# A Swin block and a depthwise convolution: normalisation arithmetic and padding moved from VectorE to GpSimd, ScalarE's order changed, the projection's tail in plain fp32

**Trace summary.** One profiled execution on the slowest core, in us unless ns is written; L12 is line 12 of the kernel. 1 busy time (PEld: TensorE's weight loads), 2 busy tenths in 40 slices (PEclk: granted clock), 3 DMA queues, 4 the chain that ended last, 5 costly groups with the idle time before them and its releaser, 6 DMA issues. The chain is left out here.

```text
span 1100.5 us, 37436 instructions; the slowest of 8 cores (1091.6 to 1100.5 us)
## 1 busy us (share of the span) xinstructions
PE 915.1 (83%) x15696; PEld 708.6 (64%) x15696; DVE 872.6 (79%) x2032; ACT 726.6 (66%) x1435; POOL 647.1 (59%) x725
## 2 busy tenths in 40 slices
PE   2699998999989897989989897989988997985108
PEld 1477876776767666777667666777666776763104
DVE  3356676879888998889888998889887997887870
ACT  0466665767767776777757875787767885874430
POOL 0544443567646775667756775667656775675350
PEclk9999999989989999999989998999989998997559
DMA  7300002000310003000300003000000100000010
GB/s 201 112 3 2 3 11 82 17 18 25 103 32 11 25 25 114 22 19 25 112 24 10 26 25 114 23 18 28 23 22 11 39 11 26 22 26 24 36 54 29
DMA packets 18168, 42.77 MB, mean 39 GB/s; under 512 B 2896, under 2 KB 15440, under 8 KB 17104
## 3 DMA queue, kind: packets, MB, share of 16 engines
q1 hardware_dynamic: 16400, 39.00, 10.8%
q10 hardware_dynamic: 1600, 1.37, 0.5%
HBM read 20.64 MB, written 19.73 MB: 37 GB/s over the span
## 5 line engine op out<-in xcount | busy, mean ns | idle before, releaser
L878 POOL TENSOR_TENSOR yt<-yt,prod 128x448 f32<-128x448 f32 (+1 forms) x240 | 253.2, 1055 | 200.4 <-ACT prod L745 182.2
L1167 DVE SCALAR_TENSOR_TENSOR psC<-x1m,weff,psC 128x392 f32<-128x392 f32 (+1 forms) x434 | 272.5, 628 | 7.5 <-ACT psC L721 5.4
L849 POOL TENSOR_TENSOR sT<-sT,mx 128x392 f32<-128x392 f32 x192 | 160.4, 844 | 105.3 <-DVE mx L983 102.3
L856 POOL TENSOR_TENSOR P<-P,rc 128x392 f32<-128x392 f32 x192 | 161.2, 851 | 57.9 <-DVE rc L997 56.6
L388 PE MATMUL psR<-xn,wm 128*128 128x400 f32 x384 | 169.8, 525 | 11.9 <-POOL xts L865 8.9
L388 PE MATMUL psO<-om,wm 128*128 128x392 f32 x256 | 124.2, 570 | 47.9 <-DVE ots L1004 47.1
L465 PE MATMUL psO<-PT,V 49*32 49x49 f32 x6144 | 108.8, 209 | 46.3 <-ACT PT L701 45.1
L465 PEld LDWEIGHTS psO<-PT,V 49*32 49x32 f32 x6144 | 81.9, 108 | 95.1 <-ACT PT L701 79.3
L691 ACT ACTIVATE P<-sT 128x392 f32<-128x392 f32 x192 | 102.0, 531 | 62.3 <-POOL sT L849 62.1
L976 DVE TENSOR_TENSOR sT<-psS,BM 128x392 f32<-128x392 f32 x192 | 107.4, 559 | 44.1 <-PE psS L409 42.3
L745 ACT ACTIVATE prod<-x1t,weff 128x448 f32<-128x448 f32 (+1 forms) x240 | 138.1, 625 | 0.4
(11 more groups left out here) (110 smaller groups left out, 1843.3 us busy)
## 6 DMA issues: line engine op xcount, KB each, us to landing
Xm<-in_x SPq DMA_DIRECT2D x7, 1568.0 KB, 8.1
out<-ym SPq DMA_DIRECT2D x55, 196.0 KB, 1.9
Xt<-in_x SPq DMA_DIRECT2D x16, 392.0 KB, 10.2
out<-yt SPq DMA_DIRECT2D x23, 224.0 KB, 2.2
Xm<-in_x SPq DMA_DIRECT2D x2, 784.0 KB, 11.7
out<-ym SPq DMA_DIRECT2D x7, 224.0 KB, 1.9
out<-yt SPq DMA_DIRECT2D x7, 140.0 KB, 2.6
out<-Xm SPq DMA_DIRECT2D x2, 224.0 KB, 2.0
```

Source lines behind the costliest of these rows:

```text
L849: TT(v, v, per_window(mx[:, u, :]), ALU.subtract).then_inc(centred, 1)
L856: TT(v, v, per_window(rc[:, u, :]), ALU.mult).then_inc(probs, 1)
L878: TT(acc, acc, product(q, i), ALU.add).then_inc(conv_p, 1)
L1167: v_.scalar_tensor_tensor(out=out, in0=v, scalar=weff[:, n % 2, 0, tap:tap + 1], in1=acc, op0=ALU.mult, op1=ALU.add).then_inc(conv_m, 1)
```

**Timings so far.**

| what | value |
|---|---|
| median of 3 runs | 1103.47 us (1101.96 to 1103.88) |
| time of the profiled execution | 1102.33 us |
| span of its slowest core | 1100.5 us (cores: 1091.6 to 1100.5 us) |
| granted TensorE clock, mean | 0.935 of full speed |
| busy: TensorE | 915.1 us (83%) |
| busy: VectorE | 872.6 us (79%) |
| busy: ScalarE | 726.6 us (66%) |
| busy: GpSimd | 647.1 us (59%) |
| the chain that ended last, by engine | VectorE 5%, TensorE 3% of the span |
| 100 to 145 us, no convolution yet: TensorE | busy 45.00 us, 902 matmul records (15,696 in all), clock 1.00 |

**Reference program.**

```python
# x: (64, 56, 56, 192); windows of 7 x 7, shift 3, 6 heads of 32 channels
def _gn(v, G=32, eps=1e-5):                     # group norm: mean and variance per image and group
    g = v.reshape(B_, H_, W_, G, C_ // G)
    m = jnp.mean(g, axis=(1, 2, 4), keepdims=True)
    s = jnp.var(g, axis=(1, 2, 4), keepdims=True)
    return ((g - m) / jnp.sqrt(s + eps)).reshape(v.shape)

def _L0_conv_ref(x, qkv_w, qkv_b, proj_w, proj_b, rel_table):
    xs = jnp.roll(x, (-SHIFT, -SHIFT), axis=(1, 2))
    xw = ...                                    # 64 windows of 49 tokens
    q, k, v = ...                               # xw @ qkv_w + qkv_b, q scaled
    attn = jnp.einsum('bwihd,bwjhd->bwhij', q, k) + bias[None, None] + mask[None, :, None]
    attn = jax.nn.softmax(attn, axis=-1)
    out = jnp.einsum('bwhij,bwjhd->bwihd', attn, v).reshape(B, NW, L, C)
    out = out @ proj_w + proj_b
    return jnp.roll(..., (SHIFT, SHIFT), axis=(1, 2))

x = x + _L0_conv_ref(_gn(x), ...)
x = x + _L1_conv_ref(_gn(x), ...)               # 3 x 3 convolution of each channel by itself, plus bias
```

**Modification.** The low part of the attention output (`o_lows`) is gone: the 64 tail channels are kept in fp32 and multiplied by a 64-row fp32 copy of the weights. The closing of a group norm is spread over three slots: VectorE only gathers; ScalarE copies the averages out of PSUM; GpSimd does all arithmetic after that and, for the second norm, the padding, at the end of its slot. The averages go to a free corner of another PSUM bank, and the matmul waits that went with the old place are dropped. ScalarE's order inside a slot is changed (the products come later), the convolution starts 14 slots behind in place of 12, the statistics run 11 ahead. In the end, TensorE's part of the last convolution no longer waits for VectorE's part.

```diff
-LAG_STATS, LAG_NORM, LAG_SCORES, LAG_OUT, LAG_PROJ, LAG_CONV, LAG_TAIL = -10, -1, 1, 2, 3, 12, 13
+LAG_STATS, LAG_NORM, LAG_SCORES, LAG_OUT, LAG_PROJ, LAG_CONV, LAG_TAIL = -11, -1, 1, 2, 3, 14, 14
...
         om = sb("om", [128, TOK])
...
+        wpt = sb("wpt", [TAIL, CH + TAIL])
         ym = sb("ym", [128, 2, (MAIN_STEP + 1) * WW])
...
-        drain_tail = parts(TAIL_DRAIN * TAIL_STEP, TAIL_ROWS - 2, [psR[:, 0, :], psC[:, 0, :]])
+        drain_tail = parts(TAIL_DRAIN * TAIL_STEP, TAIL_ROWS - 2, [psR[:, 0, :], psO[:, 0, :]])
...
                 c0 = NW + 128 * tl
-                mixed(psO[:, tl, 0:TOK], slice(c0, c0 + 128), om[:, :], ots[:, :], True).then_inc(proj_done, 1)
-
-            def averages(k, n, i, s, o):
+                mm(psO[:, tl, 0:TOK], wm[:, c0:c0 + 128], om[:, :], start=True, stop=False)
+                mm(psO[:, tl, 0:TOK], wpt[:, 128 * tl:128 * tl + 128], ot[:, :], start=False, stop=True).then_inc(proj_done, 1)
+
...
+            def averages(k, n, i, b):
...
-
-                pe.wait_ge(gn[k], upto(GN_DVE[k], n, (3 + k, 7 + k)[i], IMAGES - 1))
...
+                if i:
+                    pe.wait_ge(gn[k], upto(GN[k], n, 3, IMAGES - 1))
+                else:
+                    pe.wait_ge(gathered[k], upto(GATHER[k], n, GATHER[k], IMAGES - 1))
+
+                pe.wait_ge(v_out, upto(2, gidx(*b) - 1, 2))
+                pe.wait_ge(qk_out, upto(4, gidx(*b), 1))
                 for tl in range(2):
                     c0 = ST0 + 8 * k + 4 * i + tl
-                    p = psS[:, 2, c0:c0 + 1]
+                    p = psR[:, place(*b, 2), c0:c0 + 1]
...
-                last.then_inc(gn_pe[k], 1)
+                last.then_inc(averaged[k], 1)
...
-                    if closes(*e1):
-                        pe.wait_ge(gn[1], upto(GN_DVE[1], e1[0], 6, IMAGES - 1))
-                    if closes(*a1):
-                        pe.wait_ge(gn[0], upto(GN_DVE[0], a1[0], 5, IMAGES - 1))
                     transpose_probs(*o, 2)
...
-                if closes(*e1):
-                    averages(1, e1[0], 1, s, o)
-                if closes(*a1):
-                    averages(0, a1[0], 1, s, o)
...
-            pe.wait_ge(conv_m, 8 * ((IMAGES - 1) * STRIPS + MAIN_DRAIN))
+            pe.wait_ge(taken[1], 2 * IMAGES)
...
-            A(wth[:, :], wf, ACT.Copy).then_inc(w_high, 1)
+            def split_weights():
+                act.wait_ge(consts, 16 * CONSTS)
+                A(wth[:, :], wf, ACT.Copy).then_inc(w_high, 1)
+
+            def take_averages(k, n, i, b):
+
+                if live(*b):
+                    act.wait_ge(qk_done, upto(3, gidx(*b), 3))
+                act.wait_ge(averaged[k], upto(2, n, i + 1, IMAGES - 1))
+                act.wait_ge(gn[k], upto(GN[k], n - 1, GN[k], IMAGES - 1))
+                c0 = ST0 + 8 * k + 4 * i
...
                 act.wait_ge(v_done, upto(2, g - 2, 2))
-                A(tok(xts[0:64, r % 2, :]), wt(nt[:, :]), ACT.Copy).then_inc(high, 1)
...
-                A(by_pair(ots[0:64, :]), attended(1), ACT.Copy).then_inc(o_high, 1)
+                A(by_pair(ot[:, :]), attended(1), ACT.Copy).then_inc(o_high, 1)
...
-                if live(*m):
-                    normalise(*m, 0)
+                tail = streamed(*c, 2 * TAIL_DRAIN)
                 if streamed(*cm, MAIN_DRAIN):
                     first_tap(*cm)
                 if live(*m):
+                    normalise(*m, 0)
                     normalise(*m, 1)
-                if streamed(*c, 2 * TAIL_DRAIN):
-                    products(*c, c[1] % 2 * 2 + 0)
                 if live(*s):
                     exponentials(*s, 0)
+                if live(*m):
+                    split(*m)
                 if live(*b):
                     evacuate_qk(*b, 0)
+                if live(*o):
+                    evacuate_pt(*o, 0)
                 if live(*s):
                     exponentials(*s, 1)
-                if live(*o):
-                    evacuate_pt(*o, 0)
                 if live(*b):
                     evacuate_qk(*b, 1)
+                if live(*o):
+                    evacuate_pt(*o, 1)
                 if live(*s):
                     exponentials(*s, 2)
-                if live(*o):
-                    evacuate_pt(*o, 1)
+                if closes(*e1):
+                    take_averages(1, e1[0], 0, b)
+                if closes(*e2):
+                    take_averages(1, e2[0], 1, b)
+                if closes(*a1):
+                    take_averages(0, a1[0], 0, b)
+                if closes(*a2):
+                    take_averages(0, a2[0], 1, b)
                 if live(*b):
                     evacuate_qk(*b, 2)
                 if live(*o):
                     evacuate_pt(*o, 2)
-                if live(*m):
-                    split(*m)
-                if streamed(*c, 2 * TAIL_DRAIN):
-                    products(*c, c[1] % 2 * 2 + 1)
+                if tail:
+                    products(*c, c[1] % 2 * 2 + 0)
                 if live(*b):
                     evacuate_v(*b, 0)
                 if live(*o):
...
                 if live(*b):
                     evacuate_v(*b, 1)
+                if tail:
+                    products(*c, c[1] % 2 * 2 + 1)
...
+            def second_moments(k, n):
+
+                pool.wait_ge(taken[k], upto(2, n, 1, IMAGES - 1))
+                TT(dv[:, k, :], mv[:, k, :, 0], avg[:, k, 0, :], ALU.add).then_inc(gn[k], 1)
...
+                after(k, n, 1)
+                TT(t2[:, k, :], dv[:, k, :], dv[:, k, :], ALU.mult).then_inc(gn[k], 1)
+                after(k, n, 2)
+                TT(t2[:, k, :], t2[:, k, :], mv[:, k, :, 1], ALU.add).then_inc(gn[k], 1)
+
+            def inverse_deviations(k, n):
+
+                pool.wait_ge(pool_ready, 1)
+                pool.wait_ge(taken[k], upto(2, n, 2, IMAGES - 1))
                 if k == 0:
-
-                    pool.wait_ge(normed, upto(2, gidx(n - 1, STRIPS - 1), 2))
-                TT(rs[:, k, :], gve[:, k, :], half[:, :], ALU.pow).then_inc(gn_pow[k], 1)
-                pool.wait_ge(gn_pow[k], upto(1, n, 1, IMAGES - 1))
+                    pool.wait_ge(normed, upto(2, gidx(n - 2, STRIPS - 1), 2))
+                TT(gve[:, k, :], avg[:, k, 1, :], eps[:, :], ALU.add).then_inc(gn[k], 1)
+                after(k, n, 4)
+                TT(rs[:, k, n % 2, :], gve[:, k, :], half[:, :], ALU.pow).then_inc(gn[k], 1)
+                after(k, n, 5)
+
+            def input_norm(n):
+                inverse_deviations(0, n)
+                TT(nb1[:, n % 2, :], avg[:, 0, 0, :], rs[:, 0, n % 2, :], ALU.mult).then_inc(gn[0], 1)
+                after(0, n, 6)
+
+            def conv_weights(n):
+
+                p = n % 2
+                pool.wait_ge(bias_ready, 3)
+                pool.wait_ge(conv_m, upto(8, gidx(n - 2, STRIPS - 1), 8))
+                pool.wait_ge(prods, upto(9, step(n - 2, STRIPS - 1), 9, LAST_STEP))
+                inverse_deviations(1, n)
+                TT(mfill[:, :], avg[:, 1, 0, :], bp[:, :], ALU.add).then_inc(gn[1], 1)
+                TT(weff[:, p, :, :], cw[:, :, :], rs[:, 1, p, :].unsqueeze(2).to_broadcast([128, 2, 9]), ALU.mult).then_inc(gn[1], 1)
+                after(1, n, 6)
+                TT(ms[:, :], mfill[:, :], rs[:, 1, p, :], ALU.mult).then_inc(gn[1], 1)
+                after(1, n, 7)
+                TT(weff[:, p, :, 4], weff[:, p, :, 4], ones[:, :], ALU.add).then_inc(gn[1], 1)
+                after(1, n, 8)
+                TT(mw[:, :], ms[:, :], wsum[:, :], ALU.mult).then_inc(gn[1], 1)
+                after(1, n, 10)
+                TT(b2[:, p, :], bpc[:, :], mw[:, :], ALU.add).then_inc(gn[1], 1)
+
+            def pads(n):
+
+                copy = nc.gpsimd.tensor_copy
+                after(1, n, 11)
+                pool.wait_ge(resid, upto(4, gidx(n, STRIPS - 1), 4))
+
+                def fill(dst, rows, cols, tl, p0=0):
+                    z = zeros[p0:128, 0:rows * cols].rearrange("p (r c) -> p r c", c=cols)
+                    v = mfill[p0:128, tl:tl + 1].unsqueeze(2).to_broadcast([128 - p0, rows, cols])
+                    TT(dst, z, v, ALU.subtract).then_inc(fixed, 1)
+
+                def fixes(done):
+                    pool.wait_ge(fixed, upto(FIX, n, done, IMAGES - 1))
+
+                R, C = MAIN_ROWS, TAIL_ROWS
+                copy(x1main(n, 1, R - 2, 1, 3), x1main(n, 1, R - 2, 57, 3)).then_inc(fixed, 1)
+                copy(x1tail(n, 0, 128, 1, C - 2, 1, 3), x1tail(n, 0, 128, 1, C - 2, 57, 3)).then_inc(fixed, 1)
+                fixes(1)
+                fill(x1main(n, 0, R, 0, XW)[:, :, 0:58:57], R, 2, 0)
+                fixes(2)
+                fill(x1tail(n, 0, 128, 0, C, 0, XW)[:, :, 0:58:57], C, 2, 1)
+                fixes(3)
+                fill(x1main(n, 54, 1, 0, XW), 1, XW, 0)
+                fixes(5)
+                fill(x1tail(n, 64, 128, 26, 1, 0, XW), 1, XW, 1, 64)
+                fixes(6)
```

(142 more changed lines are left out.)

109 lines of the change are left out of this document (20 added, 89 removed).

**Predicted.** The prediction took VectorE to set the pace in strips with convolution, at 13.3 us per ordinary slot. Gains of 32 + 60 + 20 = 112 us, less about 10 for ScalarE and GpSimd nearing their limits, gave 1002 us, between 960 and 1045.

**After the run.** The kernel now needs 1.1% more time.

The changed kernel takes 1116.01 us against 1103.26 us: a ratio of 1.0112 (95% interval 1.0092 to 1.0132), slower by 1.1%, where 1002 us was forecast. The profiled execution took 1116.53 us, its slowest core 1114.5 us. Some executions, among them one of four of the changed kernel (1222.65 us) and three of five of the later kernel with GpSimd's block in another place, fell into a slower state in which the cores of one die show a lower granted clock; all ratios here compare the other executions alone.

What follows compares the result with a forecast made beforehand.

Steps and rivals of the forecast that it cites:

- TensorE's work for the projection: In each strip's projection: taken as unchanged when the low part of the attention output goes.
- The room that the prediction saw on TensorE: In strips with convolution: fully busy TensorE needs about 12 us a strip, against VectorE's ordinary slot of 13.3 us.
- 13.3 us less 0.59: VectorE's ordinary convolution slot, 13.3 us, loses the low part's 0.59 us; about 32 us over some 54 strips.
- 8 to 10 us for the small operations: GpSimd's second-norm work at one slot's end: about 23 small operations, part holding up the next slot's softmax.
- the 13 us per image: VectorE's closing of norms: second norm some 8 us, input norm 5; 5 given back, about 60 us net over 8 images.
- its own warning: Slower case, chance 0.05: GpSimd operations at 0.8 us and ScalarE's later products lose 18 us per image; about 1120 us.
- The ordinary slot: In strips with convolution: VectorE sets the pace, closing one ordinary slot 13.3 us after the other without idle time.
- The two ends: Last convolution beside VectorE's gains 33 us; two more slots cost some 10, a longer start 3: 20 us net.

**Why the prediction was wrong.**

The forecast was a gain of 100 us; it came out as a loss of 13.

**The main cause: TensorE got 1.29 us more work per strip, and it became the engine that sets the pace.** The prediction took TensorE's work for the projection as unchanged and gave no reason for it; that is the step that failed. In the first image, where TensorE is never idle, the projection of a strip took 2.13 us with the two fp32r products and takes 3.42 us with the fp32 one, and the slot grew from 12.71 to 14.03 us. With the convolution running, ordinary slots could not fall below 14.0 us either (14.2 before), whatever the other engines were relieved of: TensorE is busy 28.04 of 28.04 us over two of them. The changed kernel with the old projection put back, and nothing else, took 1059.17 us in place of 1116.01, although VectorE then has to compute the low part again.

The room that the prediction saw on TensorE was not there either. It gave TensorE about 12 us for a strip, from 902 matmul records in 45 us; the windows view of that stretch and core has 879, and the slots themselves, with TensorE never idle, took 12.71 us. That is the very slot that was forecast, 13.3 us less 0.59, so that any more work on TensorE had to lengthen it.

The groups of the profile before invite the mistake: there the two records of an fp32 product are 570 ns long each, 1.14 us together, and the two fp32r products 697 and 357 ns, 1.05 us together. But records of TensorE overlap, and their lengths are not prices: after the change two records of an fp32 product, 567 ns each, fit into 0.855 us. The starts in the timeline are prices: from one tile's projection to the next it is 1.01 to 1.12 us for an fp32 product and both fp32r products together, against 0.855 us for a single fp32 product after the change. If the fp32 product cost the same 0.855 us before, the two fp32r products beside it had cost 0.16 to 0.27 us; that split is an estimate, the 1.29 us per strip are measured. The Trainium skill, "FP8 and Floating Point Precision", section "TensorE Precision Notes", says that true FP32 takes 4 passes through the array; by that an fp32 product of 392 columns at 2.4 GHz is an estimated 0.65 us, if a pass takes a cycle for each column, and the trace, with 0.855 us from start to start, is above it and decides.

**The cost of the projection depends on its surroundings.** Put alone into the kernel before, the same new projection made it 0.6% faster (1098.09 us): the first image, where TensorE is never idle, got 11 us longer, but five of the six images after it got about 3 us shorter. There TensorE had had gaps, VectorE was relieved of the low part, and in the slots that close the second norm the granted clock rose from 0.86 to 1.00; which of these brought the gain is not separated. In the ordinary slots the cost shows only together with the rest of the change, which shortens the slot of the other engines.

**Second cause: GpSimd's block stood where it held up the next strip.** The prediction moved the closing of the norms and the padding to GpSimd, reckoned 8 to 10 us for the small operations there, and gave back 5 of the 13 us per image that VectorE's closing cost. The block is shorter than that, 20 operations in 5.6 us; but at the end of the slot it ran while the maxima of the next strip lay ready (462.75 us, taken up at 467.94). ScalarE waited 6.2 us, TensorE 3.8 us, and then TensorE worked at the lower of its two clocks (0.76 on average over the next 14 us). The Trainium skill, "PSUM — Partial Sum Buffer", section "Engine vs sequencer instructions", calls the queues of ScalarE, VectorE and GpSimd strict FIFO; the trace agrees, with 5.2 us between the maxima and their use. The first five strips of the sixth image hold the closing of one second norm and one input norm. They took 9.8 us more than five ordinary slots before and take 10.9 us more in the changed kernel: the closing gained nothing, where 8 us were forecast. With the same block one slot later, in a place where GpSimd used to wait for ScalarE, it is 4.1 us, and the time about 1071 us. The 13 us that were to be gained had been too high as well: 9.8 us, against ordinary slots of 14.2 us and not 13.3.

**Nearly the time of its own warning, by luck.** The prediction named about 1120 us for the case that a small operation costs GpSimd 0.8 us and ScalarE's later products hold up GpSimd's sums. The time came close to that, but a small operation cost 0.28 us on average. GpSimd's waits for the products did grow, from 182.2 to 214.9 us in all; but with the products as late as before and only the block moved, 45 us came back, and with the old projection alone 57.

**The ordinary slot was read from the wrong place.** Two slots of 13.3 us right after a closing slot, in which VectorE had no idle time, were taken for the steady state with VectorE as the pace-maker. VectorE was only catching up there: the strips of the same image ran at 13.8 and 14.5 us in turn. The gain that the rest of the change makes in such a slot was, if anything, larger than forecast: with the old projection put back an ordinary slot takes 13.25 us, 0.9 us less than before where 0.59 were forecast, although the low part is still computed. Which part of the change brings it was not tested.

**The two ends.** At the end, TensorE's part of the last convolution does run beside VectorE's: from the last attention output to the end of the program it is 80.6 us and was 92.8, a gain of 12 us where the forecast had 23 (33 us less 10 for two more slots). The start got 6.5 us shorter, not 3 us longer (first attention output at 58.56 and 65.05 us). Together that is 18.7 us against the 20 forecast: the sum was right, its two parts were not, which is luck. In the profiled executions that makes: start 6.5 us less, the first eight strips 10.6 more, the strips from there to the last 22.0 more, the end 12.2 less, together 14 us more.

**The total.** Without the two costs, with the old projection and the block moved, the remaining parts of the change give 1018.2 us, 7.9% less than before (ratio 0.9173 to 0.9251). So 86 of the 101 us that were forecast were there; taking back the longer projection alone brings 57 us, the place of the block alone 45, both together 98.

**A third, smaller loss, seen but not tested.** While the next input is loaded, TensorE pauses in three images of the changed kernel for 1.4, 2.3 and 2.3 us, for nothing that the profile names, and then runs at the lower clock for 10.2, 10.2 and 3.4 us; the strips concerned take 21.3, 21.5 and 18.3 us, where the same strip of another image takes 14.3. That is about 18 us; the later strips lost 22.0 us in all. With the old projection put back such strips still lose about 9.6 us, so that some 9 of the 57 us that it brings come from here and not from the projection's length. Two such strips (18.5 and 17.1 us) remain in the kernel of 1018.2 us.

The trace points to instructions that arrive late. The DMA queue that the page calls `q8 instruction` moves packets of 16 KB, between 180 and 920 us one in 7.9 us (median). During these three loads the next packet came 13.0 to 15.5 us after the one before, and each time TensorE went on 1.5 us after it had landed (landed at 174.19, 299.34 and 557.65 us, matmuls again from 175.64, 300.84 and 559.10). The only other gaps as long lie behind closing slots, where TensorE had stood still by itself. That the queue carries TensorE's instructions is inferred from its size, 2.03 MB for TensorE's 31,392 records, and no run tested it.

**What to carry to other kernels.**

Before work is moved off one engine, work out from the timeline how long every other engine needs for a slot when it is never idle; the one with the least room, here TensorE with 12.7 us and then 14.0 us, is the floor that the gain ends at, and a "free" swap of precision on it has to be priced by starts in the trace. On an engine that works in order, the place of a block counts more than its length: moving one of 5.6 us from the end of a slot to where the engine waited anyway was worth 45 us, in the six images where it had held up the next strip. Read the steady slot from many slots, and not from those just after a stall.

**What the runs showed of the hardware.**

A short wait of TensorE can cost more than its length, when the clock falls with it: after the waits of 3.8 us at the closings and of 1.4 to 2.3 us during loads, the granted clock of the changed kernel was at its lower level for 3.4 to 10.2 us, and four transposes took 1.11 us in place of 0.60 to 0.66. It does not fall each time: with the old projection and the block moved, TensorE waits up to 1.7 us between 580 and 700 us, and the granted clock of that stretch is 1.00. Three times in the changed kernel such a wait came without a visible releaser, while the next input was loaded. Windows of 3 us around one of them (us busy and instructions of TensorE, its weight loads, VectorE, ScalarE, GpSimd; granted clock, DMA share, GB/s): DMA at 0.98 and 0.76, TensorE's pause, then the granted clock at 0.61.

```profile
552.00:555.00 3.00, 3.00 (x104) 2.56 (x103) 2.33 (x5) 3.00 (x7) 2.82 (x3) 1.00 0.98 211
555.00:558.00 3.00, 1.84 (x5) 0.59 (x4) 2.62 (x6) 2.10 (x4) 2.84 (x5) 1.00 0.76 189
558.00:561.00 3.00, 1.90 (x4) 0.54 (x4) 0.00 (x0) 0.96 (x2) 2.86 (x4) 0.82 0.01 3
561.00:564.00 3.00, 3.00 (x11) 2.08 (x11) 2.68 (x6) 0.82 (x2) 1.01 (x2) 0.61 0.03 8
```

The Trainium skill, "TensorE: Matmul & The Clock Gate", section "What's actually happening", describes the same two clocks, 1.2 and 2.4 GHz, with the lower as the default, which activity releases; the trace agrees on two levels, a granted clock of 1.00 up to 471 us and of 0.50 from 472 to 478 us, around those transposes.
